# One-hot comparison with its lane numbers in PSUM, and the first row buffer moved off the experts' tiles

## The diff under test

The ring of row buffers is turned so that batch 0 uses the one in `xn`; the wait for the experts moves from ahead of batch 0 to ahead of batch 1. VectorE waits for the experts too, copies the lane numbers (128 columns, from int32) once into columns of a PSUM tile that no matmul writes, as float32, and `make_hot` compares with those instead of the bfloat16 copy in SBUF.

```diff
-        rows = [carve(hidden[0], 0, MC, ROW)[0], carve(hidden[1], 0, MC, ROW)[0],
-                carve(xn_flat, TILES * F - MC * ROW, MC, ROW)[0]]
+        rows = [carve(xn_flat, TILES * F - MC * ROW, MC, ROW)[0],
+                carve(hidden[0], 0, MC, ROW)[0], carve(hidden[1], 0, MC, ROW)[0]]
...
             pool.wait_ge(S["src_ready"], 1)
-            pool.wait_ge(S["expert_ready"], NE * NG)
             for b in range(N_MAIN):
+                if b == 1:
+                    pool.wait_ge(S["expert_ready"], NE * NG)
                 if b >= RING:
                     pool.wait_ge(S["row_free"], b - RING + 1)
...
+            lanes_row = pt[2][:, 384:384 + P]
+            dve.wait_ge(S["expert_ready"], NE * NG)
+            link(v.tensor_copy(lanes_row, iota_i[:]))
+
             def make_hot(ph, b):
...
-                v.tensor_tensor(hot[b % 2][:, 0:ph.cols], iota[:].unsqueeze(1).broadcast_to([P, ph.cols, P]),
+                v.tensor_tensor(hot[b % 2][:, 0:ph.cols], lanes_row.unsqueeze(1).broadcast_to([P, ph.cols, P]),
                                 node.unsqueeze(2).broadcast_to([P, ph.cols, P]), ALU.is_equal)\
                  .then_inc(ph.sem("hot_ready"), 1)
```

## The computation

```python
src = jnp.concatenate([edge_index[0], loops])
dst = jnp.concatenate([edge_index[1], loops])
e = jax.nn.leaky_relu(a_src[src] + a_dst[dst], negative_slope=0.2)
e_max = jax.ops.segment_max(e, dst, num_segments=M)
ee = jnp.exp(e - e_max[dst])
denom = jax.ops.segment_sum(ee, dst, num_segments=M)
alpha = ee / (denom[dst] + 1e-16)
agg = jax.ops.segment_sum(h[src] * alpha[:, :, None], dst, num_segments=M) + b_gat
# layernorm, mean over heads, top 2 of 4 experts, softmax of the two
for ei in range(NUM_EXPERTS):
    hh = jax.nn.gelu(x @ W1[ei] + b1[ei], approximate=False)
    out = out + g[..., None] * (hh @ W2[ei] + b2[ei])
```

## Where the time went without the edit

| | |
|---|---|
| median of 3 runs (lowest, highest) | 1631.06 us (1630.01, 1631.91) |
| the profiled execution | 1627.24 us, span 1625.5 us |
| busy in the span: VectorE, GpSimd | 1074.2 us (66%), 911.6 us (56%) |
| busy in the span: TensorE matmul, ScalarE | 650.8 us (40%), 350.8 us (22%) |
| chain that ended last, by engine | GpSimd 45%, TensorE 20%, issue 17%, VectorE 16% |
| chain, GpSimd gathers at L625 | 24% into `hidden`, 11% into `xn` |

### Its profile

The page is one execution under the profiler, slowest core; times in us unless marked ns, Lnnn a source line. Parts: engine busy times, 40 slices in busy tenths (PEclk is TensorE's granted clock), DMA queues, the critical chain, the costliest instruction groups (busy, mean ns, idle before and its releaser), DMA issues.

```text
span 1625.5 us, 13086 instructions
## 1 busy us (share of the span) xinstructions
PE 650.8 (40%) x4346; PEld 494.4 (30%) x4346; DVE 1074.2 (66%) x1908; ACT 350.8 (22%) x576; POOL 911.6 (56%) x763
## 2 busy tenths in 40 slices
PE   2433410167951489599994223111111111111111
PEld 2333410045741476466653222111111101111110
DVE  8999997967599988864924665273333633273355
ACT  1111131122422133222222222131112111131131
POOL 2665656265342200007725788777777777777771
PEclk9666655556665565755555555555555555555555
DMA  3111200000000030001000000010001100010000
GB/s 106 39 39 52 66 0 0 0 0 1 1 0 0 0 17 1 0 28 22 8 4 5 8 8 7 8 20 7 8 8 9 20 8 8 8 20 8 8 8 15
DMA packets 47777, 23.48 MB, mean 14 GB/s; under 512 B 28821, under 2 KB 46487, under 8 KB 47332
## 3 DMA queue, kind: packets, MB, share of 16 engines
q0 software_dynamic: 18848, 6.69, 4.6%
q1 hardware_dynamic: 28868, 16.02, 3.9%
HBM read 17.54 MB, written 5.11 MB: 14 GB/s over the span
## 4 chain that ended last, share of the span: by engine, by line
POOL 45%; PE 20%; issue 17%; DVE 16%; ACT 2%; POOLq 0%; DMA 0%; DVEq 0%; ACTq 0%
POOL hidden L625 24%; POOL xn L625 11%; DVE sort L1158 7%; DVE sort L1157 6%; PE pt L957 6%; PE pt L946 5%; POOL arena L528 3%; POOL arena L527 2%; POOL arena L530 2%; POOL arena L563 1%; PE pt L978 1%; POOL xn L553 1%; PE pt L911 1%; PE pt L986 1%; POOL h L532 1%
## 5 line engine op out<-in xcount | busy, mean ns | idle before, releaser
L625 POOL DMA_INDIRECT hidden<-table,src_main x352 | 389.5, 1107 | 146.6 <-issue 107.0
L1157 DVE TENSOR_TENSOR sort<-sort 128x512 f32<-128x512 f32 (+1 forms) x306 | 284.7, 930 | 3.6 <-ACT sort L634 1.2
L1158 DVE TENSOR_TENSOR sort<-sort 128x512 f32<-128x512 f32 (+1 forms) x306 | 271.2, 886 | 0.0
L625 POOL DMA_INDIRECT xn<-table,src_main x160 | 180.5, 1128 | 48.8 <-issue 48.8
L1479 DVE TENSOR_TENSOR_SCAN top<-fence,pt 128x128 f32<-128x128 f32 (+1 forms) x20 | 8.4, 419 | 238.7 <-ACT is_end L634 238.7
L1050 PE MATMUL pt<-ident,packed 128*128 128x128 f32 (+1 forms) x20 | 8.6, 429 | 323.2 <-ACT packed L634 323.2
L634 ACT ACTIVATE arena<-pt 128x512 f32<-128x512 f32 (+3 forms) x128 | 74.0, 591 | 196.4 <-PE pt L957 86.9
L946 PE MATMUL pt<-turned_x,w_s 64*128 64x512 f32 x128 | 108.1, 990 | 1.2 <-ACT hidden L722 1.2
L957 PE MATMUL pt<-w_s,hidden 128*128 128x64 f32 x512 | 107.6, 397 | 0.0
L957 PEld LDWEIGHTS pt<-w_s,hidden 128*128 128x128 f32 x512 | 101.9, 304 | 12.7 <-issue 12.7
L869 PE MATMUL pt<-tok_w,arena 128*128 128x128 f32 x256 | 59.0, 424 | 111.4 <-ACT arena L634 111.4
(11 more groups left out here) (326 smaller groups left out, 1565.2 us busy)
## 6 DMA issues: line engine op xcount, KB each, us to landing
arena<-in_x SPq DMA_DIRECT2D x16, 512.0 KB, 3.6
hidden<-table,src_main POOLq DMA_INDIRECT x352, 2.4
xn<-table,src_main POOLq DMA_INDIRECT x160, 2.4
sort<-in_L_ffn_edge_index SPq DMA_DIRECT2D x2, 1024.0 KB, 5.9
out<-h SPq DMA_DIRECT2D x3, 512.0 KB, 3.3
flat<-zeros SPq DMA_DIRECT2D x1, 1280.0 KB
flat<-sort SPq DMA_DIRECT2D x1, 1024.0 KB, 3.8
x_rows<-table,x_src POOLq DMA_INDIRECT x64, 2.4
```

The lines of the kernel that those rows point to most:

```text
L625: g.indirect_dma_start(rows[b % RING][:, c, :], None, table, bass.IndirectOffsetOnAxis(ap=src_main[:, at:at + 1], axis=0))\
L1157: v.tensor_tensor(lesser, lo, hi, ALU.min).then_inc(S["sorted_ops"], 1)
L1158: v.tensor_tensor(greater, lo, hi, ALU.max).then_inc(S["sorted_ops"], 1)
```

## Timing with the edit

New time over old: 0.9551, so faster.

The changed kernel took 1558.16 us, the median of 4 runs (1551.92 to 1561.24), against 1630.53 us (1629.29 to 1631.91) before: a ratio of 0.9551, 95% interval 0.9521 to 0.9582, or 72 us faster. Its profiled execution took 1558.18 us, with a span of 1556.4 us.

What follows compares the result with a forecast made beforehand. The prediction took GpSimd's gathers to pace the kernel from 826 us on. From 1631 us it took 38 us for the earlier start and 40 us for the freed gathers, giving 1553 us, range 1544 to 1580.

Steps and rivals of the forecast that it cites:

- What bounds the stage: From 826 us on, GpSimd's gathers pace the kernel: 16 batches of 32 gathers, about 40 us a batch.
- the forecast's 23 us a batch: VectorE's work in each main batch, put at some 23 us against about 40 us of GpSimd gathers.
- The start: Batch 0's gathers fill GpSimd's 39.6 us idle hole; batch 3 starts at about 970 instead of 1007.7 us: 38 us saved.
- The hold: Gathers starting inside the one-hot comparison pass with one PSUM operand; twelve comparisons at 3.36 us each: 40 us saved.
- The reason for the hold: A gather inside the comparison seems unable to fetch its row numbers while VectorE reads two SBUF operands: 4.30 instead of 0.94 us.
- The comparison's own length: The one-hot comparison should not lengthen with a PSUM operand, as the sort's 512 columns stayed at 0.69 us.
- The price of the failed case: If the comparison's hold on gathers stays, only the start is won: 1593 us, given one chance in ten.
- the way to a slower kernel: In the comparison, a half-speed PSUM read that still holds gathers: 53 us more against 38 saved, 1646 us; slower given 0.03.
- The sum: Whole kernel: 1631 less 38 for the start and 40 for the hold, 1553 us.

## Looking back

### Why the prediction was right

The main cause of the 72 us is that the one-hot comparison on VectorE no longer holds up GpSimd's gathers. With both operands in SBUF, the gather that started inside one of the 16 main comparisons (4.42 us each) took 4.0 to 5.2 us, mostly 4.30, instead of 0.94; with the lane numbers in PSUM it takes 0.94. That part alone took the kernel from 1630.6 to 1571.3 us, with 61.0 us less inside the 512 gathers. The earlier start of batch 0 alone was worth 23 us by the medians and 30.3 us counted from the sort's end, which is the store of the sorted keys (707.93 us in the profile before, 720.40 us in the one after).

**What bounds the stage.** The forecast took GpSimd's gathers as the pace from the sort's end on. It held: 62.9 us less inside the gathers and 18.6 us less idle time on GpSimd make 81.5 us, and the kernel from the sort's end to its end became 81.6 us shorter. VectorE was not near that pace: in the 44.4 us up to 1209.06 us before it was busy for 14.5 us, and the forecast's 23 us a batch fits only with its waits counted in.

**The start, forecast at 38 us.** It said that batch 0 would fill the hole of 39.6 us, that GpSimd would then stop before batch 3 until VectorE gave batch 0's buffer back, and that this moment would not move. Counted from the sort's end, VectorE finished with the buffer at 969.6 - 707.93 = 261.7 us before, and batch 3 started at 982.67 - 720.40 = 262.3 us after and at 262.3 us with the early start alone. Batch 3 came 37.5 us sooner than before (299.8 to 262.3 us). The new wait is 21.0 us long, and only 10.0 us where the comparison still holds gathers: when its gathers are not held, GpSimd is ready sooner and waits longer for the same buffer. That is why the parts, 61.2 and 30.3 us from the sort's end, come to 81.6 us together and not 91.5.

**The hold, forecast at 40 us behind batch 3's start.** From batch 3's first gather to the end it was 1625.5 - 1007.70 = 617.8 us before and 1556.4 - 982.67 = 573.7 us after: 44.1 us. The forecast priced all twelve comparisons at 4.30 - 0.94 = 3.36 us, with a gather that begins 0.94 us into the comparison. Three times, where VectorE has just added results into `h`, the gather begins 0.05 us into it and takes 5.18 us, as here in the kernel before:

```profile
1093.45 4.42 DVE L1466 TENSOR_TENSOR turned_x<-iota,sort 128x4096 bf16<-128x4096 bf16 x1
1093.50 5.18 POOL L625 DMA_INDIRECT hidden<-table,src_main  x1 [0.30 <-issue]
```

These are 0.88 us above the price each; they make up 2.6 of the missing 3.8 us.

**The reason for the hold.** It said that a gather cannot get its row numbers while VectorE reads two SBUF operands. That two SBUF operands are the condition is shown: with a float32 copy of the lane numbers in SBUF, and everything else as changed, gathers of 4.30 us came back and the kernel took 1598.7 us. That it is the fetching of row numbers that is stopped was not tried; what the traces show is only that a held gather ends some 0.8 us after the comparison. The Trainium skill (SBUF — State Buffer, Who interferes with whom) says that a VectorE instruction with two SBUF inputs contends with a GpSimd instruction that reads SBUF, and that one with at most one SBUF input, outside the 2-port perf modes, does not. The traces agree, if a gather counts as such an instruction: 4.30 us against 0.94 us.

The forecast said that none of its rows showed a VectorE operation with one SBUF operand beside a gather. The trace before does show some. While the rows of the extra phase are gathered, 45 gathers begin while VectorE runs an operation of 0.95 us that reads one SBUF operand, and none takes longer than 0.95 us:

```profile
780.03 0.95 DVE L1408 TENSOR_SCALAR_CACHE_REDUCE xn<-win_node 128x768 bf16<-128x768 bf16 x1
780.32 0.94 POOL L614 DMA_INDIRECT x_rows<-table,x_src  x1 [0.30 <-issue]
```

So a busy VectorE by itself does not hold a gather.

**The comparison's own length.** The forecast that a PSUM operand would not lengthen it held: 4.42 us before and after. So the way to a slower kernel, a PSUM read at half speed, did not arise.

**The price of the failed case, 1593 us, was too good.** It took the start as the only gain if the comparison went on holding gathers. But when batch 3 starts earlier and the holds stay, fourteen instead of twelve comparisons fall behind its start. The float32 copy in SBUF gave 1598.7 us and the early start alone 1607.8 us.

**The sum, 1553 us, against 1558 us.** The terms were 78 us, the stage gave 81.6 us, and the medians show 72 us, so some 9 us were lost ahead of the change. That the total came so near is in part luck, as the two misses point opposite ways. In the profiled execution the sort ended 12.5 us later than before, though its instructions are the same. Of these, 9.2 us arose at one exchange of the sort, where VectorE waits for keys that TensorE transposes, and TensorE runs the experts' matmuls too. Here are two stretches before, and then one after (us, busy times and counts of PE, PEld, DVE, ACT and POOL, PEclk, DMA share, GB/s), and the wait of VectorE for the transposed keys, before and then after:

```profile
643.00:662.00 19.00, 14.93 (x76) 10.25 (x76) 16.58 (x28) 8.47 (x10) 0.00 (x0) 0.84 0.00 0
662.00:675.00 13.00, 13.00 (x66) 8.25 (x64) 12.77 (x22) 5.29 (x7) 0.00 (x0) 0.97 0.01 1
```

```profile
643.00:671.00 28.00, 27.22 (x79) 17.53 (x79) 18.43 (x31) 6.39 (x9) 0.00 (x0) 0.50 0.00 1
```

```profile
662.19 0.69 DVE L1157 TENSOR_TENSOR sort<-pt,sort 128x512 f32<-128x512 f32 x1 [2.54 <-ACT sort L634]
```

```profile
674.66 0.69 DVE L1158 TENSOR_TENSOR sort<-pt,sort 128x512 f32<-128x512 f32 x1 [11.76 <-ACT sort L635]
```

At the same exchange of the sort VectorE waited 2.54 us where TensorE's granted clock was 0.84, and 11.76 us where it was 0.50, the lower of its two levels (1.2 GHz). The other three profiles go the same way: 11.78 and 11.76 us at 0.50 with the lane numbers in PSUM alone and with the early start alone, 2.54 us at 0.84 with the float32 copy in SBUF. No run set the clock, so that it is the cause is read from these five stretches and was not tried.

Which stretch gets which level differs from execution to execution: the sort ended at 707.93, 712.33, 710.65, 720.93 and 720.40 us in five profiles with the same sort. Beside the experiments, six of the seven runs of the kernel before lay between 1617.5 and 1636.7 us and the seventh at 1642.3 us, so a difference of 5 us from the forecast is within what this stage does by itself. Whether the change makes a late end of the sort likelier stays open.

### What to carry to other kernels

Where GpSimd's indirect gathers set the pace, look at the gathers that are longer than their fellows and at what VectorE runs beside them; here an elementwise operation with two SBUF operands held a gather that began inside it until it ended, and putting a small repeated operand in PSUM freed the gather without lengthening the operation. When a buffer is made free earlier, work out which later wait takes the gain back: here the wait for batch 0's buffer took back 21 of 40 us. Where a stage ahead of the change drifts by ten microseconds from run to run, count from a landmark between that stage and the change.

### What the runs showed of the hardware

The hold has no middle: inside the same 4.42 us of VectorE time, GpSimd ran one gather with the lane numbers in SBUF (4.30 us) and three with them in PSUM (0.94 to 0.95 us each).

What decides is which of the two starts first. In the kernel before, a gather that began 0.08 us ahead of a comparison of the extra phase took its usual 0.94 us, while the next one, begun inside the comparison, took 1.95 us:

```profile
893.98 0.94 POOL L625 DMA_INDIRECT hidden<-table,src_main  x1 [0.30 <-issue]
894.06 2.29 DVE L1466 TENSOR_TENSOR turned_x<-iota,x_node 128x2048 bf16<-128x2048 bf16 x1
895.22 1.95 POOL L625 DMA_INDIRECT hidden<-table,src_main  x1 [0.30 <-issue]
```

In all 20 comparisons of each kernel with both operands in SBUF, the gather that began inside ended 0.81 to 0.83 us behind the comparison, even one that began only 0.04 us into it. VectorE lost nothing by this: the main comparison took 4.42 us beside gathers, whether it held one or not.

Short operations with two SBUF operands hold as well: a subtraction of 0.82 us stretched the gather that started 0.31 us after it to 1.32 us, which ended 0.81 us behind the subtraction, the same distance as behind the long comparison (0.83 us).
